# Turning value sums to rows: four 32-bit transposes in place of four products with a fold matrix

### What does this kernel compute?

```python
def _L1_attn_ref(x, Wq, Wk, Wv, Wo, E):
    ...
    scores = jnp.einsum('bhqd,bhkd->bhqk', q, k)
    ...
    bias = jnp.einsum('bhqd,kqd->bhqk', q, R)
    scores = scores + bias
    attn = jax.nn.softmax(scores, axis=-1)
    out = jnp.einsum('bhqk,bhkd->bhqd', attn, v)
    out = out.transpose(0, 2, 1, 3).reshape(B, T, D)
    return out @ Wo.T
```

### What was edited?

The four products of `Os` blocks (stationary) with `fold` (a 128 x 36 matrix of zeros and ones that packs the four heads' nine rows together) become four 32-bit transposes of the first 106 partitions of those blocks. The rows that come out are 106 wide with a head every 32 columns, so VectorE reads them with a stride of 32. The fold matrix is no longer built at the start of the kernel.

```diff
+    FW, F0 = (J - 1) * 32 + W + 1, P // 2
...
-    idf, idb, fold = con["idf"], con["idb"], con["fold4"]
+    idf, idb = con["idf"], con["idb"]
...
                     pe.wait_ge(s_os, c + 1)
                     for t in range(GRP):
-                        last = nc.tensor.matmul(out[:, 256 + t * 64:256 + t * 64 + J * W], Os[:, t * P:(t + 1) * P], fold[:], start=True, stop=True)
+                        last = nc.tensor.transpose(out[:, F0 + t * FW:F0 + (t + 1) * FW], Os[0:FW, t * P:(t + 1) * P], idf[0:FW, 0:FW])
                     last.then_inc(s_f, 1)
...
                     dve.wait_ge(s_f, c + 1)
-                    got = psT[:, n % RR, 256:512].rearrange("p (t k) -> p t k", t=GRP)[:, :, 0:J * W].rearrange("p t (j d) -> p t j d", d=W)
-                    v.reciprocal(rz[:], got[:, :, :, DH]).then_inc(s_rz, 1)
+                    rows = psT[:, n % RR, F0:F0 + GRP * FW].rearrange("p (t k) -> p t k", t=GRP)
+                    heads = lambda at, width: bass.AP(rows.tensor, rows.offset + at, [rows.ap[0], [FW, GRP], [32, J], [1, width]])
+                    v.reciprocal(rz[:].unsqueeze(3), heads(DH, 1)).then_inc(s_rz, 1)
...
-                    v.tensor_tensor(out.rearrange("p t (j d) -> p t j d", d=DH), got[:, :, :, 0:DH],
+                    v.tensor_tensor(out.rearrange("p t (j d) -> p t j d", d=DH), heads(0, DH),
                                     spread(rz[:].unsqueeze(3), [P, GRP, J, DH]), ALU.mult).then_inc(s_div, 1)
...
-    fold4 = sb("fold4", [P, 4 * (DH + 1)])
...
-                    v.memset(fold4[:], 0.0).then_inc(s_fold, 1)
...
-                    dve.wait_ge(s_fold, 1)
-                    for j in range(4):
-                        v.tensor_copy(fold4[32 * j:32 * j + 32, j * (DH + 1):(j + 1) * (DH + 1)], con["fold"][32 * j:32 * j + 32, :]).then_inc(s_fold, 1)
...
-                    dve.wait_ge(s_fold, 5)
```

More of the change, by code:

```diff
@@ L1822, in sandwich @@
     place, placei, again = sb("place", [P, 1 + E]), sb("placei", [P, 1 + E], U32), sb("again", [P, E, NT])
-    fold4 = sb("fold4", [P, 4 * (DH + 1)])
-    con = {"idf": idf, "idb": idb, "fold4": fold4, "blk": blk, "below": below, "ones": ones, "j": cf[:, 0:1], "jfac": cf[:, 1:3],
+    con = {"idf": idf, "idb": idb, "blk": blk, "below": below, "ones": ones, "j": cf[:, 0:1], "jfac": cf[:, 1:3],
            "rev": cf[:, 3:3 + E], "sel16": cf[:, 3 + E:3 + 2 * E],
-           "fold": cf[:, 3 + 2 * E:3 + 2 * E + DH + 1],
            "dump": place[:, 0:1], "slot0": place[:, 1:1 + E], "again": again}
@@ L1843, in sandwich @@
         with phase(nc, "load") as pl:
-            s_x, s_in, s_pi, s_id, s_fold = [pl.sem(f"x{b}") for b in range(B)], pl.sem("in"), pl.sem("pi"), pl.sem("id"), pl.sem("fold")
+            s_x, s_in, s_pi, s_id = [pl.sem(f"x{b}") for b in range(B)], pl.sem("in"), pl.sem("pi"), pl.sem("id")
             s_var, s_std, s_own = pl.sem("var"), pl.sem("std"), pl.sem("own")
```

### What did one profiled run look like?

One profiled execution on the slowest core, in us unless ns is written; L12 is line 12 of the kernel. 1 busy time (PEld: TensorE's weight loads), 2 busy tenths in 40 slices (PEclk: granted clock), 3 DMA queues, 4 the chain that ended last, 5 costly groups with the idle time before them and its releaser, 6 DMA issues. The chain is left out here.

```text
span 1486.6 us, 37473 instructions
## 1 busy us (share of the span) xinstructions
PE 1283.3 (86%) x14259; PEld 897.4 (60%) x14259; DVE 898.6 (60%) x2433; ACT 796.1 (54%) x1572; POOL 729.7 (49%) x1348
## 2 busy tenths in 40 slices
PE   5999999889999996217899347999999999999957
PEld 2678888748888885213677223655666566565535
DVE  5656666456666665680233265777777777767552
ACT  3556666546666563000322164777777777777643
POOL 1667767427777760017145414555655555565500
PEclk9999999999999997559899766999999999999979
DMA  7620000062000000711255358877776666666300
GB/s 222 97 43 2 2 2 2 2 131 41 3 2 2 2 2 1 268 64 55 57 112 89 65 119 242 253 226 214 225 207 195 196 191 201 191 196 189 112 1 29
DMA packets 116476, 158.02 MB, mean 106 GB/s; under 512 B 15480, under 2 KB 102392, under 8 KB 114880
## 3 DMA queue, kind: packets, MB, share of 16 engines
q1 hardware_dynamic: 109512, 150.74, 35.7%
q0 software_dynamic: 6784, 4.87, 2.4%
HBM read 87.73 MB, written 67.83 MB: 105 GB/s over the span
## 5 line engine op out<-in xcount | busy, mean ns | idle before, releaser
L354 DVE CUSTOM_DVE_ANT_0 t_Z<-t_psS,a0b_L 128x1024 f32<-128x1024 f32 x256 | 312.0, 1220 | 134.6 <-issue 116.5
L403 ACT ACTIVATE t_Pt<-t_psT 128x512 f32<-128x512 f32 x512 | 278.4, 597 | 196.6 <-PE t_psT L294 195.7
L372 POOL TENSOR_SCALAR t_Z<-t_Z,t_m 128x1024 f32<-128x1024 f32 x256 | 286.7, 1120 | 0.0
L835 ACT ACTIVATE t_Pt<-t_psT 128x512 f32<-128x512 f32 x384 | 215.6, 597 | 131.6 <-PE t_psT L655 65.6
L294 PE MATMUL t_psT<-idf,t_Z 128*128 128x128 f32 x2048 | 272.0, 277 | 0.0
L294 PEld LDWEIGHTS t_psT<-idf,t_Z 128*128 128x128 f32 x2048 | 238.9, 142 | 48.9 <-issue 10.9
L729 DVE TENSOR_REDUCE t_mm<-t_psS 128x1 f32<-128x640 f32 (+1 forms) x256 | 219.0, 856 | 76.3 <-PE t_psS L628 60.3
L628 PE MATMUL t_psS<-a1b_KT,a1b_QT 72*128 72x512 bf16 (+3 forms) x672 | 206.4, 336 | 2.3 <-DVE t_mm L730 2.2
L283 PE MATMUL t_psS<-a0b_KT,a0b_QT 72*128 72x512 bf16 x512 | 155.4, 385 | 5.5 <-PEq L78 3.3
L810 POOL TENSOR_SCALAR t_Zb<-t_Zb,t_neg 128x384 f32<-128x384 f32 (+1 forms) x256 | 138.9, 559 | 6.6
L642 PE MATMUL t_psT<-idf,t_Zb 128*128 128x128 f32 x704 | 135.5, 283 | 0.3 <-ACT t_Pt L835 0.3
(11 more groups left out here) (349 smaller groups left out, 1698.5 us busy)
## 6 DMA issues: line engine op xcount, KB each, us to landing
t_A<-relative_rows SPq DMA_DIRECT2D x192, 192.0 KB, 3.0
relative_rows<-t_rows SPq DMA_DIRECT2D x172, 192.0 KB, 2.3
relative_rows<-hT SPq DMA_DIRECT2D x84, 192.0 KB, 2.4
t_A<-relative_rows SPq DMA_DIRECT2D x64, 128.0 KB, 2.7
a1b_QT<-query_parts SPq DMA_DIRECT2D x24, 192.0 KB
x_B<-in_b SPq DMA_DIRECT2D x1, 4096.0 KB
x_A<-in_a SPq DMA_DIRECT2D x1, 4096.0 KB
a0b_QT<-query_parts SPq DMA_DIRECT2D x6, 576.0 KB
```

The costliest lines, as they stand in the source:

```text
L354: nc.vector.tensor_tensor_reduce(out=Z[:, j, :], in0=psS[:, u % 2, :], in1=L[:, qt, :], scale=1.0, scalar=3e38, op0=ALU.add, op1=ALU.min, ...
L372: nc.gpsimd.tensor_scalar(Z[:, j, :], Z[:, j, :], -1.0, m[:, j:j + 1], ALU.mult, ALU.add).then_inc(s_sub, 1)
L403: nc.scalar.activation(Pt[:, g % 2, j, half * (N // 2):(half + 1) * (N // 2)], psT[:, half_item(u, half) % RR, :], ACT.Exp).then_inc(s_exp, 1)
L835: nc.scalar.activation(Pt[q % PR], psT[:, unit_item(G, i) % RR, :], ACT.Exp).then_inc(s_exp, 1)
```

### How long did it take before?

| what | value |
|---|---|
| time, median of 3 runs | 1492.23 us (1483.85 to 1494.73) |
| time of the profiled execution | 1488.45 us |
| span of its profile | 1486.6 us |
| busy, TensorE products | 1283.3 us (86%) |
| busy, TensorE weight loads | 897.4 us (60%) |
| busy, VectorE | 898.6 us (60%) |
| busy, ScalarE | 796.1 us (54%) |
| busy, GpSimd | 729.7 us (49%) |

### What happened to the run time?

About level: a run takes 0.46% less time than it did.

The changed kernel takes 1481.84 us, the median of 20 runs (1475.35 to 1489.17), against 1487.96 us of 20 runs of the kernel before (1482.85 to 1494.73). The two medians lie 6.1 us apart. The ratio is estimated at 0.9954, with a 95% interval from 0.9939 to 0.9969: the changed kernel is 0.46% faster, some 6.8 us of 1488.

The account below looks back on a forecast made before the run. The prediction took TensorE to bound the second attention. It summed 6.9 us from 16 turns and 0.7 us from the setup to 7.6 us: 1492.2 - 7.6 = 1484.6, predicted as 1485 us, range 1477 to 1493.

Parts of the forecast that it names:

- TensorE is the limit in the second attention, and what is saved there reaches the end: Second attention: TensorE is busy 98.4 of 100 us, so time off its queue comes off the end nearly in full.
- A turn becomes 0.43 us shorter, 6.9 us in all: Second attention's 16 turns: four transposes take at most 0.49 us against 0.92 us for four products, removing 6.9 us.
- VectorE's reads, further apart, cost nothing: VectorE's two instructions per turn: as many PSUM elements, only further apart, and with slack, so nothing was counted.
- The setup adds 0.7 us: Kernel start: four small copies of 0.74 us together disappear near the loading phase's end, perhaps 0.7 us more off.
- Transposes that don't overlap with loads, about 1504 us: Turns: 106-partition transposes not overlapping the next weight load cost over 0.4 us each, some 0.8 us more per turn.

### Why was the prediction right?

The forecast was 1485 us (1477 to 1493), from a gain of 7.6 us; the measured time is 1481.84 us and the measured gain 0.46% (0.31% to 0.61%), some 6.8 us on 1488 us. The main cause is what was forecast: a turn, the four operations with which TensorE turns the value sums of four groups to rows, keeps it for 0.42 us in place of 0.92 us, 16 times, in a stage in which TensorE is busy for 98% of the time. The forecast took off from a median of three runs, 1492.23 us; over 20 runs the kernel before has a median of 1487.96 us, so the absolute time was forecast 3 us too high. The gain, not the absolute time, is what the mechanism speaks of. That its sum came so near is in part luck, as a term too small and one too large offset each other.

- **TensorE is the limit in the second attention, and what is saved there reaches the end.** Right, and shown up to the end of that stage. Five kernels differ in how long a turn keeps TensorE, and the distance from the first to the last turn follows it nearly one for one, over 15 steps:

| how the rows are turned | one turn, us | first to last turn, us | ratio to the kernel before |
|---|---|---|---|
| four transposes (the change) | 0.42 | 453.51 | 0.9954 (0.9939 to 0.9969) |
| four transposes, the fold matrix still built at the start | 0.42 | 453.51 | 0.9946 (0.9928 to 0.9965) |
| four products with the fold matrix (before) | 0.92 | 461.27 | 1 |
| four products with the identity, 106 columns | 0.98 | 461.86 | 0.9997 (0.9977 to 1.0017) |
| the four transposes, three times over | 1.15 | 464.43 | 1.0015 (0.9997 to 1.0032) |

- **A turn becomes 0.43 us shorter, 6.9 us in all.** The mechanism is right and the term was a little too small: it becomes 0.50 us shorter, 8.0 us in 16 turns. The duration came from the first layer's transposes of 128 columns (0.49 us for four), and those of 106 columns take 0.42 us.
- **Why the new turn is shorter.** It is the kind of operation. With the same operands issued as products in place of transposes, nothing else changed, the kernel took 1489.16 us, the time of before. A 32-bit product shows as two instructions with a weight load of 192 ns each, a transpose as one, with a load of 141 ns. In the products' turns the weight loads are busy all the time, and one instruction starts 0.11 us after the other, with 36 columns or with 106. That these loads, more than the products, set the pace fits the rows but was not isolated.
- **The number of partitions doesn't change a weight load.** Loads of the products take 192 ns from 128 partitions and from 106, and those of 32-bit transposes 142 ns from 128 and 141 ns from 106. The Trainium skill's page "TensorE: Matmul & The Clock Gate", section "LDWEIGHTS (loading the stationary operand)", says that the time of a load goes by its columns and not by its partitions. The trace agrees on the partitions; all these loads have 128 columns.
- **VectorE's reads, further apart, cost nothing.** Right: its two instructions take 258 and 291 ns, before and after. So the slack that the forecast saw for them was not put to the test.
- **The setup adds 0.7 us.** Leaving out the four copies that build the fold matrix at the start, 0.74 us of VectorE, was counted at 0.7 us, and this term was too large. In the three profiles without them the first transpose of the first attention begins 9.19 to 9.20 us after the first token statistics, in the two with them 9.69 us after. That is 0.49 us earlier, since VectorE then waits for ScalarE. What of it reaches the end is not shown: with the new turn and the old setup together the kernel took 1480.80 us, no more than without the setup, and the intervals of the two ratios are each some 5 us wide.
- **Transposes that don't overlap with loads, about 1504 us.** This way to end slower did not come about: the four transposes start 0.09 to 0.15 us apart, though each is 254 ns long. (At 0.8 us more in each of 16 turns its sum comes to 1505 us.)

The gain from the first turn to the end of the second attention is 7.76 us between the turns and 0.50 us behind the last one, 8.26 us; the two profiled spans (1486.6 and 1480.1 us) lie only 6.5 us apart. Up to the first turn the one profile of the kernel after took 0.36 us more. In profiles of the three other kernels the first turn begins at 954.18, 960.07 and 960.60 us, so this lies within what that part varies by from one execution to the next. From the output projection behind the second attention to the end it took 1.4 us more, 66.3 in place of 64.9 us, and there the granted clock differs. These are the first 6 us of that part, before and after:

```profile
core 0: us, PE busy (x) PEld busy (x) DVE busy (x) ACT busy (x) POOL busy (x), PEclk, DMA share, GB/s
1421.69:1427.69 6.00, 5.77 (x37) 5.45 (x38) 4.37 (x19) 2.05 (x4) 0.00 (x0) 0.72 0.01 3
...
1413.79:1419.79 6.00, 6.00 (x27) 5.71 (x28) 3.63 (x15) 1.79 (x3) 0.00 (x0) 0.50 0.01 3
```

In both kernels TensorE waits 2.61 us just ahead of this part. In the one profile after, the clock is then at its lower level, 1.2 GHz, for all of the 6 us (0.50 of full), in the one before for only part of them (0.72). The kernel with the new turn and the old setup has 0.75 there, so the long low stretch is no mark of the new turn. At 0.22 of 6 us, an estimate from these two lines, the clock would account for 1.3 of the 1.4 us; no run isolates it.

### What carries over to other kernels?

A 32-bit product with zeros and ones that only turns and packs data may be better issued as a transpose, even if more columns come out than are wanted: here 0.42 us in place of 0.92 us, with 106 columns in place of 36, and the reads of the wider rows took no longer. The Trainium skill's page "Perfetto Trace Analysis", section "Transposes", advises to use the transpose for a logical transpose in place of a standard product, and the runs here agree, 0.42 against 0.98 us with the same operands. Before counting on such a gain, find one engine that is busy throughout in that stage, and afterwards measure the distance between the same two places of the program: it shows 7.8 us plainly where whole times scatter by 12 to 14 us.

### What was not expected of the hardware?

Columns hardly count in these small 32-bit products: from 36 to 106 columns (and from 128 to 106 partitions) a turn of four grew from 0.92 to 0.98 us. In a run of 32-bit transposes the starts lie 0.109 us apart with 128 columns and partitions (the first layer's turn) and 0.091 us apart with 106 of each; which of the two counts was not separated. And a set of four transposes costs 0.42 us alone but 0.365 us as an addition to a run of them, as the second one starts 0.146 us after the first and each later one 0.091 us after its predecessor. So a cost read from a short burst overstates what more of the same will cost.
